# Attention maxima computed from the 96-row score stacks instead of 32-row operand tiles

**Profiler page.** How to read it: one execution, slowest core, us unless ns; L and a number is a source line. 1 busy time by engine, 2 the same in 40 slices (tenths; PEclk the granted TensorE clock), 3 DMA queues, 4 the chain that set the end, 5 groups by cost and what they waited for, 6 DMA issues and landing times. The chain is left out here.

```text
span 1547.2 us, 21389 instructions
## 1 busy us (share of the span) xinstructions
PE 1401.6 (91%) x6865; PEld 854.6 (55%) x6865; DVE 945.4 (61%) x1498; ACT 674.1 (44%) x1216; POOL 513.0 (33%) x518
## 2 busy tenths in 40 slices
PE   8899967999999999999998750499999999999996
PEld 6444423444434343434433640388888888888885
DVE  2777766665656565666641572367667667667764
ACT  2223202555555555555554220354445454445443
POOL 1122120121212121212122377345545545544544
PEclk9999976999999999999999555599999999999998
DMA  9432265161314050503000810366766766776766
GB/s 304 138 109 95 76 151 114 29 164 29 82 29 95 16 110 1 110 16 68 1 2 24 278 56 1 98 145 172 196 189 179 184 163 167 187 199 172 195 166 156
DMA packets 106172, 180.46 MB, mean 117 GB/s; under 512 B 28450, under 2 KB 55586, under 8 KB 101730
## 3 DMA queue, kind: packets, MB, share of 16 engines
q1 hardware_dynamic: 85218, 136.39, 31.2%
q0 software_dynamic: 20896, 43.34, 13.4%
HBM read 131.32 MB, written 48.09 MB: 116 GB/s over the span
## 5 line engine op out<-in xcount | busy, mean ns | idle before, releaser
L637 DVE TENSOR_REDUCE max_part<-m_bank 128x2 f32<-128x1024 f32 (+2 forms) x320 | 326.1, 1061 | 212.5 <-PE m_bank L714 149.6
L620 ACT ACTIVATE probs<-s_bank 128x512 f32<-128x512 f32 (+3 forms) x640 | 307.6, 533 | 268.1 <-PE s_bank L755 266.8
L771 PE MATMUL o_bank<-probs,v_all 128*33 128x512 f32 (+3 forms) x1280 | 266.2, 537 | 0.0
L1372 POOL DMA_INDIRECT out<-y_sb,rows_i x96 | 177.2, 1846 | 182.9 <-DVE y_sb L1485 162.5
L755 PE MATMUL s_bank<-q_st,k_st 98*128 98x512 f32 (+3 forms) x640 | 230.7, 433 | 5.7 <-ACT probs L620 5.6
L755 PEld LDWEIGHTS s_bank<-q_st,k_st 98*128 98x128 f32 x640 | 106.2, 190 | 154.9 <-issue 79.3
L1555 PE MATMUL gu<-x_p,w_gu_p 128*128 128x320 f32 x1152 | 176.5, 311 | 2.8 <-DVE x_p L1455 2.8
L1555 PEld LDWEIGHTS gu<-x_p,w_gu_p 128*128 128x128 f32 x1152 | 173.8, 190 | 7.5 <-DVE x_p L1455 3.0
L589 POOL TENSOR_SCALAR_AFFINE_SELECT probs<-probs 128x256 f32<-128x256 f32 x128 | 52.0, 406 | 298.4 <-ACT probs L620 297.2
L1350 POOL DMA_INDIRECT x_g<-x_norm,rows_g x102 | 107.3, 1052 | 102.3 <-issue 80.1
L714 PE MATMUL m_bank<-k_m,q_m 32*128 32x512 f32 (+3 forms) x640 | 115.3, 434 | 19.0 <-DMA k_m<-qk_parts 10.6
(11 more groups left out here) (178 smaller groups left out, 1858.3 us busy)
## 6 DMA issues: line engine op xcount, KB each, us to landing
w_gu<-in_w_gu SPq DMA_DIRECT2D x35, 768.0 KB, 5.2
q_st<-qk_parts SPq DMA_DIRECT2D x48, 256.0 KB, 7.8
k_st<-qk_parts SPq DMA_DIRECT2D x48, 256.0 KB, 8.7
w_d<-in_w_d SPq DMA_DIRECT2D x35, 256.0 KB, 5.3
w_d<-in_w_d SPq DMA_DIRECT2D x70, 128.0 KB, 5.8
c_gu<-in_w_gu_s SPq DMA_DIRECT2D x17, 512.0 KB, 9.1
qk_parts<-part_hi SPq DMA_DIRECT2D x32, 256.0 KB, 2.5
qk_parts<-part_lo SPq DMA_DIRECT2D x32, 256.0 KB, 2.9
```

The lines of the kernel that those rows point to most:

```text
L620: nc.scalar.activation(probs[:, blk % KEEP_P, q0:], s_bank[:, h, q0:], ACT.Exp, scale=DH ** -0.5).then_inc(s_exp, 1)
L637: nc.vector.tensor_reduce(max_part[:, :, i, c], m_bank[:, u % 2, :, 0:w], AX.X, ALU.max).then_inc(s_red, 1)
L771: last = nc.tensor.matmul(o_bank[64 * h:64 * h + DH + 1, c % 2, q0:], v_all[:, kt + j, 2 * st + h, :], probs[:, (4 * n + 2 * j + h) % KEEP ...
L1372: nc.gpsimd.indirect_dma_start(out=d["out"], out_offset=bass.IndirectOffsetOnAxis(ap=rows_i[b][0:m, j, 0:1], axis=0), in_=y_sb[b][0:m, j, ...
```

**Old kernel.**

| | before |
|---|---|
| median of 3 runs | 1549.27 us (1548.85 to 1554.04) |
| the profiled execution's own time | 1548.91 us |
| its span in the profile | 1547.2 us |
| PE busy in the span | 1401.6 us (91%) |
| DVE / ACT / POOL busy | 945.4 / 674.1 / 513.0 us |
| mean granted clock of TensorE | 0.935 |

**Task.**

```python
q = _apply_rotary(qkv[:, :, 0], cos, sin)
k = _apply_rotary(qkv[:, :, 1], cos, sin)
v = qkv[:, :, 2]
scores = jnp.einsum('bthd,bshd->bhts', q, k * scale)
scores = scores + causal_mask
attn = jax.nn.softmax(scores, axis=-1)
out = jnp.einsum('bhts,bshd->bthd', attn, v)
```

**Modification.** The tiles q_m and k_m and their loads are gone. A unit multiplies the first 96 rows of the same stacks that the scores read, so its product is the sum of all three parts, and its two heads read the same rows, 0 to 95, of two different tiles. The first pair's units run before its stacks are whole and read rows 0 to 31 of each head's stack alone; these rows are loaded first, in two halves, and are left out of that pair's stack load. The maxima of later pairs wait for the whole stack of their pair.

```diff
-        q_m = sb("q_m", [P, T], F32R)
-        k_m = sb("k_m", [P, T], F32R)
@@ load_stack
                     for r, (qp, kp) in enumerate([(0, 0), (0, 1), (1, 0)]):
+                        if pair == 0 and r == 0:
+                            continue
                         rows = slice(r * DH, (r + 1) * DH)
@@
-            def load_max_operands(pair, b, cols, loaded):
-                src = slice(pair * 2 * DH, (pair + 1) * 2 * DH)
-                rows = slice(2 * DH * b, 2 * DH * (b + 1))
-                sp.dma_start(q_m[rows, cols].bitcast(F32), parts[0, 0, src, cols]).then_inc(loaded, 16)
-                sp.dma_start(k_m[rows, cols].bitcast(F32), parts[0, 1, src, cols]).then_inc(loaded, 16)
+            def load_first_high_parts(cols, loaded):
+                for h in range(2):
+                    src = slice(h * DH, (h + 1) * DH)
+                    sp.dma_start(q_st[0][h][0:DH, cols].bitcast(F32), parts[0, 0, src, cols]).then_inc(loaded, 16)
+                    sp.dma_start(k_st[0][h][0:DH, cols].bitcast(F32), parts[0, 1, src, cols]).then_inc(loaded, 16)
@@ step
-                    if (ahead, b) == (0, BATCHES - 1) and st + 2 < PAIRS:
-                        sp.wait_ge(s_max[1], (st + 1) * BATCHES)
-                        load_max_operands(st + 2, s, whole, s_ml[s])
                     if first and n == 0:
-                        load_max_operands(1, 1, whole, s_ml[1])
                         load_stack(1, 1)
@@
-            load_max_operands(0, 0, slice(0, half), s_ml[0])
-            sp.wait_ge(s_ml[0], 32)
+            load_first_high_parts(slice(0, half), s_ml)
+            sp.wait_ge(s_ml, 64)
             load_stack(0, 0)
-            load_max_operands(0, 0, slice(half, T), s_ml2)
+            load_first_high_parts(slice(half, T), s_ml2)
@@ tensor
+            def stack_landed(pair):
+                return (pair // 2 + 1) * 192 - (64 if pair % 2 == 0 else 0)
@@ unit
+                r = slice(0, DH if first else QK_ROWS)
                 for h in range(2):
-                    r = slice((2 * b + h) * DH, (2 * b + h + 1) * DH)
-                    last = nc.tensor.matmul(m_bank[:, u % 2, h, 0:w], q_m[r, i * P:(i + 1) * P],
-                                            k_m[r, c * CH:c * CH + w], start=True, stop=True)
+                    last = nc.tensor.matmul(m_bank[:, u % 2, h, 0:w], q_st[b][h][r, i * P:(i + 1) * P],
+                                            k_st[b][h][r, c * CH:c * CH + w], start=True, stop=True)
@@ batch
                 if b == 0 and ahead:
-                    pe.wait_ge(s_ml[pair % 2], (pair // 2 + 1) * 32)
+                    pe.wait_ge(s_ld[pair % 2], stack_landed(pair))
@@ steps
                         if n == 0:
-                            pe.wait_ge(s_ld[s], (st // 2 + 1) * 192)
+                            pe.wait_ge(s_ld[s], stack_landed(st))
```

More of the change, by code:

```diff
@@ L469, in attention @@
         s_ld = [sem(f"stack{b}_loaded") for b in range(2)]
-        s_ml = [sem(f"max_operands{b}_loaded") for b in range(2)]
-        s_ml2 = sem("max_operands_second_half_loaded")
+        s_ml = sem("first_high_parts_loaded")
+        s_ml2 = sem("first_high_parts_second_half_loaded")
         s_max = [sem(f"max_scores{k}_done") for k in range(2)]
@@ L518, in place_max @@
                                      neg_rows[r:r + 4, cq % 2, :].bitcast(F32)).then_inc(s_mrow[cq], 16)
-            whole, half = slice(0, T), T // 2
+            half = T // 2
             def step(st):
@@ L707, in unit @@
                 if first and i == TT // 2 and c == 0:
-                    pe.wait_ge(s_ml2, 32)
+                    pe.wait_ge(s_ml2, 64)
                 for to, cq in rows_of(0, u // 2 - 1):
@@ L783, in _ @@
             pe.wait_ge(s_cst, 4)
-            pe.wait_ge(s_ml[0], 32)
+            pe.wait_ge(s_ml, 64)
             for b in range(LEAD // 2):
```

**After the run.** New time over old: 1.0043, so close to no change.

| | before | after |
|---|---|---|
| median | 1548.88 us (1546.7 to 1554.04, 18 runs) | 1555.83 us (1552.5 to 1561.58, 18 runs) |
| ratio | | 1.0043, 95% interval 1.0032 to 1.0054 |
| the profiled execution's own time | 1548.91 us | 1559.94 us |
| its span in the profile | 1547.2 us | 1558.2 us |
| PE busy | 1401.6 us | 1420.8 us |

The changed kernel is slower by 0.43%, about 7 us; 71 us more had been forecast. The times of the stages are starts of groups in the two traces; a step is one pair of heads, step 0 the first. The profiled execution of the changed kernel was one of its slower ones, 4.1 us above its median.

The account below looks back on a forecast made before the run. PE was taken to bound the attention: 75 to 90 us more for the maxima, less 10 to 15 us of hidden waits for ACT, operand loads cancelling out. Net 71 us more: 1620 us, 1588 to 1645 in 8 of 10 cases.

Parts of the forecast that it names:

- PE sets the pace of the attention: Attention, 260 to 780 us: PE almost always busy, DVE about 0.63, ACT 0.55, so a maxima batch's PE cost enters every step.
- The two heads overlap on two strips before and no longer after: Maxima matmuls: two heads on different 32-row strips overlap, four taking 0.66 us; after the change both read rows 0 to 95.
- On shared rows each maxima matmul costs 0.33 us, as the scores do, and no weight load hides: Maxima batch: four matmuls go from 0.72 towards 1.3 us, 0.5 to 0.6 us more, some 75 to 90 us in all.
- Waits for ACT take up part of it: Second scores of a slot: a longer batch hides part of their wait for ACT, taking 10 to 15 us off.
- The dropped operand loads are worth nothing in the end: Lead-in: dropping the loads saves a few us only, given back because the first pair's heads now share one strip.

**Why the prediction was wrong: the price of a matmul in one form was taken from groups at a change of form.**

The measured time went up as forecast, but by 7 us (1548.88 to 1555.83) and not by 71. Below, a step is one pair of heads; a slot has two score matmuls, a batch of four maxima matmuls and two score matmuls again; and the form of a matmul is what rows and columns of the array it takes: 32 rows are one form, 96, 98 or 128 rows behave as one other, and the output product with its 33 columns is a third. Some runs had short exponentials, in which ACT computes at most 256 of up to 512 columns, so that PE hardly waits for it. Point by point:

- **PE sets the pace of the attention: right, with a gap.** A longer batch did lengthen each of steps 1 to 6, by 0.92 us (73.51 to 74.43). But PE's busy time, over 99% of these steps, contained waits: with short exponentials the six steps of the kernel before fell from 441.06 to 430.74 us, and PE's busy time in them from 439.21 to 427.83 us, with the same 2235 matmuls. So the busy time of this profile holds time in which an issued matmul waits.
- **The two heads overlap on two strips before and no longer after: right.** In the trace before, the two heads' matmuls of a unit start 3 ns apart (371.145 and 371.148 us); after, every 0.23 us. With short exponentials, 32-row maxima with both heads on one strip made the six steps 47.0 us longer than on two strips (477.78 against 430.74 us), 0.39 us a batch. The Trainium skill, TensorE: Matmul & The Clock Gate, Part 3, Measured speedup vs the span model, puts about 4 ns on each further matmul of such a group; the trace agrees.
- **On shared rows each maxima matmul costs 0.33 us, as the scores do, and no weight load hides: wrong, and this is the step that failed.** It made a batch of four 1.3 us and the sum 0.5 to 0.6 us a batch. Four 512-column matmuls of 96 rows took 0.93 us from start to start, 0.23 each; the whole maxima group went from 0.60 to 0.83 us a batch (71.87 to 99.67 us over 120 batches). The score pairs took 0.66 us for another reason: the pair stood between groups of other forms. Ahead of it stood the output product (128 rows, 33 columns), and the 32-row maxima came behind. Each side left about 0.1 us of a weight load open: 0.34 and 0.33 us, where the same step inside one form took 0.23.
- **What the change gives back on that side was left out of the sum.** The maxima now have the scores' form. So the first of them starts 0.23 us after the scores and not 0.33; the second scores follow an unmasked batch in the same way, and the turned row of maxima (a transpose of the finished maxima) costs 0.03 us ahead of a batch and not 0.20. By the sum over steps 1 to 6 with short exponentials, the maxima take 27.8 us more, the scores 12.6 us less (141.69 to 129.13), the turned rows 4.2 us less (4.90 to 0.72) and the masks 0.1 us more: net 11.15 us on PE, 0.093 us a batch where 0.5 to 0.6 had been forecast. The test of the form alone, the changed kernel with its maxima cut to 32 rows on the same strip, took 1593.34 us, 37.5 us more than with 96 rows, though it multiplies a third of the rows; the idle time of the maxima's weight loads went from 2.9 to 32.8 us (290 to 760 us), and it had been 34.4 us in the kernel before. The Trainium skill, TensorEngine Tiling, Key Properties, says that a change of the tiling mode, not just of the tile, drains the engine; the 0.33 us at each change against 0.23 us inside one form agree. The second matmul after a change came late too, by 0.34 us; no run shows why.
- **Waits for ACT take up part of it: right, for the batch that was forecast.** 10 to 15 us were forecast, beside a batch longer by 0.5 to 0.6 us. With 32-row maxima on one strip, a batch longer by 0.39 us, the six steps grew by 47.0 us with short exponentials and by 36.7 us with full ones (441.06 to 477.76): the waits took up 10.3 us, all that the kernel before had. The changed kernel's batch is longer by 0.093 us only, and they took up 5.6 us: 11.15 us on PE, of which 5.5 us were left with the full exponentials.
- **The dropped operand loads are worth nothing in the end: right.** The second wait for them in the lead-in went away (10.6 to 5.4 us of waits for DMA), yet the first scores started at 250.13 us against 249.97. The heads of the first pair share a strip now, at 1.2 GHz, and PE was busy for 11.29 us of the 15 from 225 to 240 us where it had been 6.83. No run separates the two.

The main cause of the measured outcome: the maxima left their own two strips, and with them the overlap of the two heads, for the row form of the scores. Over six of eight steps, with short exponentials, the lost overlap costs 47.0 us (430.74 to 477.78, 32 rows on one strip), and 35.9 us of it come back because maxima and scores share one form and their weight loads hide (477.78 to 441.89, 96 rows). 11.15 us are left on PE, and 5.6 us of these go into waits for ACT that were there already. So 5.5 us are left in these steps (441.06 to 446.60).

The attention as a whole ended 9.3 us later (start of the last turn of outputs, 842.66 to 851.95 us): 0.2 us ahead of the first scores, 3.2 in the first step (77.13 to 80.37), 5.5 in steps 1 to 6 and 0.3 in the last. Of the 3.2 us, 2.7 fall in the first 8 slots of the first step, where the maxima still belong to the first pair and read 32 rows of one strip, between scores of 98. These windows read, before and after:

```profile
249.97:281.48 31.51, 30.97 (x136) 12.96 (x134) 20.22 (x27) 17.11 (x35) 4.71 (x10) 0.82 0.47 101
```

```profile
250.13:284.35 34.22, 33.96 (x135) 15.96 (x133) 20.31 (x29) 17.21 (x35) 4.71 (x10) 0.83 0.20 41
```

From start to start the eight batches of maxima took 9.87 us there instead of 6.36: they lose the overlap and get nothing back for it, as in the test of the form. The granted clock rose at nearly the same time in both (261.3 and 261.7 us).

Not settled: the two profiles lie 11.0 us apart and the medians 7.0. Behind the attention, where the code is the same, the changed kernel took 1.7 us more than the one before (706.2 and 704.5 us); the changed kernel with 32-row maxima took 702.3 us there. So 1.7 us is within the scatter of that part, and one profile of each kernel does not tell where the other microseconds went.

**What to carry to other kernels.**

The price of a matmul is read from a long row of its own kind, start to start, not from a pair that stands between groups of another row or column form; in this kernel that alone is 0.23 against 0.33 us. A small group in a tile form of its own, placed between groups of another, paid at both of its ends here, so packing heads on strips was worth its overlap less the changes of form: 0.39 less 0.30 us a batch. To see whether an engine that looks full does wait, shorten the engine that it may wait for, in both kernels, and compare their difference.

**What the runs showed of the hardware that was not expected.**

- The number of rows of a matmul had no price: on one strip of 32 rows as on 96 rows, the third and fourth 512-column maxima of a batch started 0.23 to 0.24 us after the one before. A batch of four 32-row matmuls between groups of 98 rows even took longer, 1.13 against 0.93 us, for its changes of form.
- Weight loads hide on shared rows. With 96 rows, both heads and the scores use the same rows of the array, and yet a load starts 3 ns after the matmul before it and the next matmul 0.23 us later. The Trainium skill, TensorE: Matmul & The Clock Gate, Part 3, The mechanism, has loads overlap with running matmuls only where their row groups differ; here the measurement decides against that. Part 2, Step-by-step, of the same page of the Trainium skill names a second way, a load into the background weight buffer; the trace is in keeping with it, but shows no buffer.
- The clock's return came 9.6 us apart in two kernels with almost the same lead-in: the kernel before, and its variant with short exponentials, which fills probs on GpSimd there. PE read 5.00 of 5 us busy from 255 to 260 us in both, at 1.2 GHz. From 260 to 270 us their windows read so, before first:

```profile
260.00:270.00 10.00, 10.00 (x50) 4.63 (x50) 5.76 (x6) 6.68 (x13) 0.45 (x2) 0.94 0.36 76
```

```profile
260.00:270.00 10.00, 10.00 (x33) 3.78 (x32) 4.18 (x4) 3.33 (x9) 0.00 (x0) 0.50 0.29 62
```

The granted clock rose at 261.3 us in one and at 270.9 us in the other, after a stretch at 1.2 GHz in both. The first step took 77.13 us and 79.86 us, although the second had less to do. No run shows what decided the moment. So first steps are compared only where the clock rose at the same time, as it did before and after the change.
